# Edge groups in another order, with the scores combined in slices during the score stage

### What is the reference?

```python
xn = layernorm(x)                                  # [2500, 512]
h_e, h_r = xn @ W_e[h], xn @ W_r[h]                # 8 heads of 64
diff  = h_r[dst] - h_r[src]
score = s_src[src] + s_dst[dst] + diff @ a_dif + abs(diff) @ a_abs + (h_r[src] * h_r[dst]) @ a_prd
alpha = leaky_relu(score, 0.2)                     # [80000, 8]
att   = softmax of alpha over the edges with the same src, per head
gnn   = segment_sum(att * h_e[dst], src)           # [2500, 512]
x = x + gnn + mix(xn)                              # mix: attention over learned slices
x = x + ffn(layernorm(x))                          # top-1 of 8 experts and a shared one
```

### What does the change do?

The groups are taken in another order: the first group of each of the 16 pieces, then the second of each, and so on, 21 rounds ("rows") of 16 or 15 groups. The score array in DRAM is laid out by part, row, head and piece. When a row's scores are stored, SyncE loads its four parts back as slices of 256 columns, and VectorE adds them, applies the leaky step and runs the forward scan over the slice, between the steps of the score stage and carrying the scan on from the slice before. The index loads of ScalarE follow the order, so one load of four groups reads four separate pieces of 512 bytes. The keys are 16-bit integers in place of 32-bit, are fetched at the start of the score stage, and the reset marks are made there in four parts. The softmax keeps the backward scan, which takes the forward scan's result as its input, the exchange of the piece ends, and the rest in four stretches in place of three. `alpha` and `from_left` take the space of `x`, which is read a second time in the gather stage. The row buffers of both gathers are shared, and the first six groups of message rows are gathered in the softmax block.

```diff
...
+ROWS_OF_PIECES = [[(c, x) for c in range(CHUNKS) if c * PIECE_GROUPS + x < MAX_GROUPS] for x in range(PIECE_GROUPS)]
+ORDER = [one for row in ROWS_OF_PIECES for one in row]
+ROW_END = [sum(len(row) for row in ROWS_OF_PIECES[:x + 1]) for x in range(PIECE_GROUPS)]
...
+def stretches_of(n, size):
+    begin = n
+    while begin < n + size:
+        end = begin + 1
+        while end < n + size and ORDER[end][1] == ORDER[begin][1]:
+            end += 1
+        yield begin - n, end - begin, ORDER[begin]
+        begin = end
...
+                v.tensor_copy(source_16[:, :, :], source_of[:, :, :])
...
-        rows = [sb(f"rows_v{q}", [P, GROUP, EW]) for q in range(RING)]
+        assert len(rows) == RING
...
             return min(k * (SET_PAIRS + 1) + SET_PAIRS, USES - 1)
+        def stores_of(u):
+            k, left = divmod(u, SET_PAIRS + 1)
+            if left == SET_PAIRS or u == USES - 1:
+                return HEADS * len(list(stretches_of(k * SET, min(SET, MAX_GROUPS - k * SET))))
+            return PARTS * len(list(stretches_of(2 * (u - k), 2)))
...
         def stores_before(use):
-            return sum(HEADS if u % (SET_PAIRS + 1) == SET_PAIRS or u == USES - 1 else PARTS for u in range(use % BUFS, use, BUFS))
+            return sum(stores_of(u) for u in range(use % BUFS, use, BUFS))
...
+        def row_step(n):
+            for x in range(PIECE_GROUPS):
+                if n == min(ROW_END[x] - 1 + ROW_AFTER, MAX_GROUPS - 1 - 2 * (PIECE_GROUPS - 1 - x)):
+                    return x
+            return None
...
+            def wait_stores(uses):
+                for u in range(uses, uses + BUFS):
+                    sp.wait_ge(score_out[u % BUFS], 16 * stores_before(u))
+
+            def load_row(x, uses):
+                wait_stores(uses)
+                if x == PIECE_GROUPS - 1:
+                    sp.wait_ge(zeros_out, 16 * (PARTS + 1))
+                at_least(sp, rows_used, x)
+                for part, to in enumerate((alpha[:, x * GE:(x + 1) * GE], from_left[:, x * GE:(x + 1) * GE], other[0][:, :], other[1][:, :])):
+                    sp.dma_start(to, scores[part, x, :, :].rearrange("h (c e) -> (h c) e", e=GE)).then_inc(row_in, 16)
+
+            for h in range(HEADS):
+                fetch_keys(h)
+            sp.wait_ge(zeros_set, 1)
+            for part in range(PARTS + 1):
+                zero_part = scores[part, short_rows[0]:PIECE_GROUPS, :, (CHUNKS - 1) * GE:CHUNKS * GE].rearrange("x h e -> (x h) e")
+                sp.dma_start(zero_part, other[0][0:len(short_rows) * HEADS, :]).then_inc(zeros_out, 16)
+            sp.wait_ge(zeros_out, 16 * (PARTS + 1))
+            loaded = 0
             for n in range(MAX_GROUPS // 2):
                 u = use_of(n)
-                if n % KEYS_APART == KEYS_APART - 1 and n // KEYS_APART < HEADS:
-                    fetch_keys(n // KEYS_APART)
                 sp.wait_ge(score_kept, u + 1)
                 for c in range(PARTS):
-                    sp.dma_start(scores[c * HEADS:(c + 1) * HEADS, n * 2 * GE:(n + 1) * 2 * GE],
-                                 score[u % BUFS][c * STRIP:c * STRIP + HEADS, :]).then_inc(score_out[u % BUFS], 16)
+                    for i, size, (piece, x) in stretches_of(2 * n, 2):
+                        sp.dma_start(scores[c, x, :, piece * GE:(piece + size) * GE],
+                                     score[u % BUFS][c * STRIP:c * STRIP + HEADS, i * GE:(i + size) * GE]).then_inc(score_out[u % BUFS], 16)
                 if ends_set(2 * n + 1):
                     k = n // SET_PAIRS
...
                     sp.wait_ge(score_kept, u + 1)
                     for h in range(HEADS):
-                        sp.dma_start(scores[PARTS * HEADS + h, k * SET * GE:(k * SET + size) * GE].rearrange("(t e) -> t e", e=P),
-                                     score[u % BUFS][h * SET * GROUP:(h * SET + size) * GROUP, 0:P]).then_inc(score_out[u % BUFS], 16)
-            for u in range(USES, USES + BUFS):
-                sp.wait_ge(score_out[u % BUFS], 16 * stores_before(u))
-            sp.wait_ge(zeros_out, 16 * (GROUPS - MAX_GROUPS))
+                        for i, size, (piece, x) in stretches_of(k * SET, min(SET, MAX_GROUPS - k * SET)):
+                            row = h * SET * GROUP + i * GROUP
+                            sp.dma_start(scores[PARTS, x, h, piece * GE:(piece + size) * GE].rearrange("(t e) -> t e", e=P),
+                                         score[u % BUFS][row:row + size * GROUP, 0:P]).then_inc(score_out[u % BUFS], 16)
+                if loaded < PIECE_GROUPS - 1 and n * 2 + 1 >= -(-ROW_END[loaded] // SET) * SET + 3 and n * 2 + 1 < MAX_GROUPS - 1:
+                    last_set = (ROW_END[loaded] - 1) // SET
+                    load_row(loaded, use_of_terms(last_set) + 1)
+                    loaded += 1
+            while loaded < PIECE_GROUPS:
+                load_row(loaded, USES)
+                loaded += 1
...
                 for j in range(GROUP):
-                    tile = n * GROUP + j
+                    tile = group_at(n) * GROUP + j
                     nc.gpsimd.indirect_dma_start(rows[q][:, j, :], None, tab_v,
                                                  bass.IndirectOffsetOnAxis(ap=edge["dst"][:, tile:tile + 1], axis=0)).then_inc(gathered[q], 16)
...
@@ -1036,14 +1101,43 @@
                 ins = v.scalar_tensor_tensor(of_chunk[1], of_chunk[0], chunk_ratio[:, i:i + 1], of_chunk[1], ALU.mult, ALU.add)
                 ins.then_inc(z_set, 1)
-            in_turns(TURNS, ((5, multiply), (0, locate)), TURN)
+            def make_reset(n, q, turn):
+                step = n - RESETS_FROM
+                if 0 <= step < RESETS:
+                    if step == 0:
+                        dve.wait_ge(keys_in, 16 * 3 * HEADS)
+                    begin, end = step * RESET, min((step + 1) * RESET, PIECE + 1)
+                    link(v.tensor_tensor(reset[:, begin:end], keys[:, begin + 1:end + 1], keys[:, begin:end], ALU.not_equal))
+                    v.tensor_scalar(reset[:, begin:end], reset[:, begin:end], -BIG, None, ALU.mult).then_inc(resets_made, 1)
+
+            def add_row(x):
+                at = slice(x * GE, (x + 1) * GE)
+                one = alpha[:, at]
+                dve.wait_ge(row_in, 16 * (PARTS + 1) * (x + 1))
+                link(v.tensor_tensor(one, one, from_left[:, at], ALU.add))
+                link(v.tensor_tensor(one, one, other[0][:, :], ALU.add))
+                link(v.tensor_tensor(one, one, other[1][:, :], ALU.add))
+                link(v.scalar_tensor_tensor(one, one, 0.2, one, ALU.mult, ALU.max))
+                dve.wait_ge(resets_made, RESETS)
+                before = from_left[:, x * GE - 1:x * GE] if x > 0 else -BIG
+                link(v.tensor_tensor_scan(from_left[:, at], reset[:, at], one, before, ALU.add, ALU.max))
+                dve.sem_inc(rows_used, 1)
+
+            def add_rows(n, q, turn):
+                x = row_step(n)
+                if x is not None and x < PIECE_GROUPS - 1:
+                    add_row(x)
+
+            link = linker(dve, row_link)
+            in_turns(TURNS, ((5, multiply), (0, locate), (6, make_reset), (13, add_rows)), TURN)
+            add_row(PIECE_GROUPS - 1)
...
             def turn_differences(n, q, turn):
-                block_of[q] = pe.value_load(group_block[0:1, DS(n, 1)], min_val=0, max_val=NB - 1)
+                block_of[q] = pe.value_load(group_block[0:1, DS(group_at(n), 1)], min_val=0, max_val=NB - 1)
...
             def fetch_ids(n, q, turn):
                 if q % ID_GROUPS == 0:
                     at_least(act, located, (n - TURN + ID_GROUPS) // 2)
-                    act.dma_start(ids[q // ID_GROUPS][:, :], local_ids[DS(n, ID_GROUPS), :].rearrange("g x -> (g x)").partition_broadcast(L)).then_inc(ids_in[q // ID_GROUPS], 16)
+                    s = q // ID_GROUPS
+                    for i, size, (piece, x) in id_loads(n):
+                        of_row = local_ids.rearrange("(c x) e -> x c e", x=PIECE_GROUPS)[x, piece:piece + size, :]
+                        act.dma_start(ids[s][:, i * GE:(i + size) * GE].rearrange("p (c e) -> p c e", e=GE), of_row.partition_broadcast(L)).then_inc(ids_in[s], 16)
...
-        alpha, from_right, in_last = sb("alpha", [P, PIECE]), sb("from_right", [P, PIECE]), sb("in_last", [P, PIECE], BF16)
         own = keys[:, 1:PIECE + 1]
-        in_first = own.bitcast(F32)
+        highest = from_left
+        in_last, in_first = reset[:, 0:PIECE], own.bitcast(BF16)
         end_keys, nothing = sb("end_keys", [P, 2]), sb("nothing", [P, 1])
...
-        STRETCH = 4 * BATCH
+        STRETCH = 3 * BATCH
...
-            for k, part in enumerate(score_parts):
-                if k == 2:
-                    sp.wait_ge(scores_in[1], 16)
-                sp.dma_start(part, scores[k * HEADS:(k + 1) * HEADS, :].rearrange("h (c x) -> (h c) x", c=CHUNKS)).then_inc(scores_in[k], 16)
...
+        @block.gpsimd
+        def _(pool):
```

(115 more changed lines are left out.)

36 lines of the change are left out of this document (13 added, 23 removed).

### What does the profiler show before the change?

How to read it: one execution, slowest core, us unless ns; L and a number is a source line. 1 busy time by engine, 2 the same in 40 slices (tenths; PEclk the granted TensorE clock), 3 DMA queues, 4 the chain that set the end, 5 groups by cost and what they waited for, 6 DMA issues and landing times. The chain is left out here.

```text
span 2627.8 us, 44312 instructions
## 1 busy us (share of the span) xinstructions
PE 2244.5 (85%) x12782; PEld 1616.8 (62%) x12782; DVE 1926.3 (73%) x2911; ACT 1072.5 (41%) x2424; POOL 1599.2 (61%) x1551
## 2 busy tenths in 40 slices
PE   3898868999999999999960588888999888768897
PEld 3555547777777777777740466666666665554343
DVE  7799966777777777777778677877777777774222
ACT  1333324454545545454540444444444444423121
POOL 2233327777777777777730477777777777711343
PEclk7899989999999999999985799999999999989999
DMA  5111228888888888888852577777777777754342
GB/s 173 36 53 50 56 58 228 227 223 221 224 228 223 220 228 225 218 229 225 221 179 96 168 219 218 222 224 211 218 223 222 223 216 213 214 216 146 103 128 88
DMA packets 174359, 480.32 MB, mean 183 GB/s; under 512 B 38718, under 2 KB 57118, under 8 KB 172221
## 3 DMA queue, kind: packets, MB, share of 16 engines
q0 software_dynamic: 115920, 383.18, 52.7%
q1 hardware_dynamic: 44054, 68.54, 8.3%
q10 hardware_dynamic: 14166, 25.77, 3.3%
HBM read 433.89 MB, written 45.42 MB: 182 GB/s over the span
## 5 line engine op out<-in xcount | busy, mean ns | idle before, releaser
L1010 POOL DMA_INDIRECT rows_v<-target_rows,edge_dst x664 | 749.1, 1128 | 212.4 <-issue 163.7
L1311 POOL DMA_INDIRECT rows_e<-message_rows,edge_dst x664 | 632.2, 952 | 328.2 <-issue 191.6
L1403 PE MATMUL ps_sum<-messages,node_onehot 128*125 128x260 f32 x2656 | 646.6, 394 | 120.3 <-issue 62.8
L1403 PEld LDWEIGHTS ps_sum<-messages,node_onehot 128*125 128x125 f32 x2656 | 487.1, 190 | 284.2 <-issue 137.7
L1033 DVE SCALAR_TENSOR_TENSOR w_abs<-w_abs,corner 128x512 f32<-128x512 f32 x664 | 468.8, 748 | 199.0 <-ACT w_abs L1096 199.0
L1096 ACT ACTIVATE w_abs<-ps_w 128x1024 f32<-128x1024 f32 x332 | 340.1, 1024 | 481.2 <-PE ps_w L1057 477.8
L1057 PE MATMUL ps_w<-source_onehot_t,edge_space 125*128 125x256 bf16 x3984 | 491.0, 273 | 0.0
L1325 DVE TENSOR_TENSOR messages<-rows_e,ps_beside 128x1040 f32<-128x1040 f32 x332 | 409.1, 1232 | 78.3 <-DMA rows_e<-message_rows,edge_dst 77.2
L1057 PEld LDWEIGHTS ps_w<-source_onehot_t,edge_space 125*128 x3984 | 389.4, 98 | 43.5
L1052 PEld LDWEIGHTS ps_w<-ident,rows_v 128*128 128x128 f32 x2656 | 295.6, 141 | 122.7 <-issue 103.1
L1052 PE MATMUL ps_w<-ident,rows_v 128*128 128x128 f32 x2656 | 352.4, 276 | 17.2 <-DMA rows_v<-target_rows,edge_dst 17.2
(11 more groups left out here) (397 smaller groups left out, 2256.1 us busy)
## 6 DMA issues: line engine op xcount, KB each, us to landing
edge_ids<-local_ids ACTq DMA_DIRECT2D x83, 250.0 KB
rows_v<-target_rows,edge_dst POOLq DMA_INDIRECT x664
rows_e<-message_rows,edge_dst POOLq DMA_INDIRECT x664, 3.8
up_t<-in_up_dram SPq DMA_DIRECT2D x4, 2048.0 KB, 18.1
scores<-score SPq DMA_DIRECT2D x498, 16.0 KB
edge_space<-scores SPq DMA_DIRECT2D x2, 2688.0 KB, 12.1
scores<-score SPq DMA_DIRECT2D x328, 8.0 KB
message_rows<-row_e SPq DMA_DIRECT2D x20, 253.9 KB
```

The source lines that it names most:

```text
L1010: nc.gpsimd.indirect_dma_start(rows[q][:, j, :], None, tab_v, bass.IndirectOffsetOnAxis(ap=edge["dst"][:, tile:tile + 1], axis=0)).then_in ...
L1311: nc.gpsimd.indirect_dma_start(rows[q][:, j, :], None, tab_e, bass.IndirectOffsetOnAxis(ap=edge["dst"][:, tile:tile + 1], axis=0)).then_in ...
L1403: ins = nc.tensor.matmul(ps_sum[q % SUMS][:, half, 0:HALF], onehot[q % MARKS][:, j, :], messages[q % BUFS][:, j, half * HALF:(half + 1) * ...
```

### How fast was the old version?

| what | value |
|---|---|
| time, median of 3 (lowest to highest) | 2630.08 us (2626.53 to 2631.08) |
| the profiled execution's own span | 2627.8 us |
| TensorE (PE) busy | 2244.5 us, 85% |
| VectorE (DVE) busy | 1926.3 us, 73% |
| GpSimd (POOL) busy | 1599.2 us, 61% |
| ScalarE (ACT) busy | 1072.5 us, 41% |
| gathers of target rows (score stage) | 664, 1128 ns each on GpSimd |
| gathers of message rows (gather stage) | 664, 952 ns each on GpSimd |
| DMA queue share of 16 engines: gathers | 52.7% |
| DMA moved over the span | 480.32 MB, mean 183 GB/s |

### What was expected?

The prediction took TensorE to bound the score stage and one VectorE chain the softmax. It summed 2630 - 55 (softmax) + 6 (last slice) + 5 (late gathers) - 6 (gather stage) = 2580 us, range 2558 to 2606.

### What happened to the run time?

Run time stayed within half a per cent, down by 0.37%.

The changed kernel takes 2620.53 us (median of 5, 2619.82 to 2621.8) against 2630.08 us for the kernel before, a ratio of 0.9963 with a 95% interval of 0.9951 to 0.9975. It is 10 us faster where 50 us were forecast. The profiled execution has a span of 2619.4 us, 8.4 us less than before.

A forecast was written before the change was run, and what follows sets the result against it.

The forecast's parts named there:

- The softmax loses 55 us: Between score and gather stages: of a 101.7 us stretch hanging almost wholly on one VectorE chain, 47 us stay and 55 go.
- 6 us come back at the end of the score stage, for the last slice of scores: End of the score stage: storing, reading back, adding and scanning the last slice adds about 6 us.
- TensorE hardly notices the adding and scanning of score slices on VectorE: Score stage: slices take VectorE some 2.5 us in every 16 groups, against 9 us of slack there.
- Late gathers cost 5 us, as DMA goes to 0.92: Score stage: DMA's share rises from 0.84 towards 0.92, with 5 us allowed for gathers that come late.
- Two terms of 4 points each: Score stage: index loads in 512-byte pieces raise DMA's share by about 4 points, and slice loads add as much.
- The second reading of x, 5 MB, competes with the following gathers, so I count 6 us gained: Gather stage: fetching six groups ahead removes most of 8.5 us before the first product; with x's competition, 6 us gained.
- The gain from gathering the first six groups of message rows early: Gather stage: most of the 8.5 us between the first gather's issue and the first product goes.
- The outcome that the forecast named on the other side: Score stage: DMA at 0.92 falls behind, groups take 3.06 us instead of 2.86, 66 us lost, 2641 us; slower given 0.04.

### Why was the prediction right in direction and wrong in size?

The changed kernel took 2620.5 us, 10 us less than before, where 2580 us were forecast. The main cause of the small gain is the order of SyncE's loads at the start of the gather stage. The changed kernel reads x, 5 MB, a second time, and puts it first in the queue. The key tile that the mix layer needs after some 16 groups of edges stands behind it and was issued 65.9 us after the stage began. ScalarE waited 49.9 us for it, and since ScalarE also makes the node marks, TensorE stood still for 44.8 us, and then VectorE and GpSimd too. With the tile put ahead of x and the same bytes moved, the changed kernel took 2579.9 us and not 2620.5; with the second reading alone added to the kernel before, in front of the key tiles, that kernel took 36.6 us more.

- **The softmax loses 55 us.** Right in mechanism and nearly in size: 101.1 us became 49.4, a gain of 51.7. The forecast had 47 us left. In a kernel with no gathers beside it, the softmax takes 46.0 us. The rest is the two round trips through DRAM, for which VectorE waits 3.84 and 5.12 us beside gathers and 2.26 and 3.33 us alone, each time after a pass of 1.6 us that already runs during the trip. The forecast priced each trip at 4.6 us, read where nothing ran beside it, and moved the gathers in there without asking what they would meet.
- **6 us come back at the end of the score stage, for the last slice of scores.** Right: from TensorE's last head product to the softmax 12.05 us pass in place of 6.54, 5.5 more.
- **TensorE hardly notices the adding and scanning of score slices on VectorE.** Right: from 600 to 1300 us TensorE is busy for all 700 us, with 35 us more of VectorE beside it.
- **Late gathers cost 5 us, as DMA goes to 0.92.** Wrong in its cause. DMA's share in the steady score stage went from 0.84 to 0.86 only, and nothing was lost there. Two terms of 4 points each were too large. A 512-byte packet of the index loads took 30 ns and not the 45 ns taken from other small packets, which is 0.7 points (at 45 ns four times the packets would have been 5 points, not the 4 written); the score stores and slice loads together took 1.8 points more. The 10.7 us that the score stage did lose lie at its start: they are the 24 loads of keys now issued there, to which the forecast gives no price. With no key loads, and with the key tiles ahead of x, the kernel took 2569.9 us in place of 2579.9, and the score stage was back at the length that it had before the change (969.5 and 969.35 us). Fetching the keys one head at a time over the next eight pairs of groups gave nothing (2621.0 us against 2620.5); TensorE then started 7.4 us earlier and stopped later, 5.68 us of it at one wait for one-hot marks.
- **"The second reading of x, 5 MB, competes with the following gathers, so I count 6 us gained".** This step failed, and carries the miss: the gather stage did not gain 6 us but lost 26.3 (860.2 us in place of 833.9). The step treated the load as bandwidth that the gathers lack, and did not ask what stands behind it in SyncE's queue. Without any second reading the kernel took 2582.0 us, no less than with x behind the key tiles (2579.9), so its bandwidth costs nothing that can be measured; its place in one queue cost 40.6 us. The gain from gathering the first six groups of message rows early was in turn set too low. GpSimd sets the pace of the gather stage: 664 issues, each 0.95 us and 0.30 us between, are 830 us, of the 833.9 us before. By that, the twelve issues moved into the softmax are worth up to 15 us and not only the wait for the first rows. Putting them back into the gather stage cost 11.7 us there and gave back 4.2 us in the softmax; the whole kernel took 10.1 us more by the medians.

The outcome that the forecast named on the other side, DMA falling behind in the score stage until the kernel takes 2641 us, did not come either: TensorE was busy without a gap there.

With the hole out of the way, the 2580 us of the forecast and the 2579.9 us measured agree by luck, because errors nearly cancel. In the trace of that kernel the softmax gained 4 us less than forecast and the start of the score stage lost 6 us more, against 7 us more gained by the gathers ahead.

The Trainium skill, page "DMA: Bandwidth & Descriptors", section "Queues, rings and completion order", says that the sync queue has one ring on each DMA engine and that descriptors are consumed in ring order. The trace agrees as far as it goes: with three key tiles issued ahead of x ScalarE went on, and with the same tiles issued behind x it waited 49.9 us. But the order in the rings can account only for the 18.0 us between the issue of the tile and its arrival; the 65.9 us before that passed before SyncE had issued the tile at all.

### What carries over to other kernels?

A load that nobody needs soon still delays all that is issued behind it on the same queue: when a change adds a large load, list what stands behind it in that queue and when each of these is first needed, and issue by need, large ones cut and put between. When a wait list shows every engine waiting for another, follow it to the one that waits for a DMA. And small loads near a stage's start can cost more than all the steady work that a change adds: here 10 us, both when issued at once and when spread over some 50 us, while in the kernel before, about 100 us apart, the same loads with twice the bytes left TensorE without a gap.

### What did the runs show of the hardware that was not expected?

- SyncE itself was held up while it issued: the four loads of x took 53.98 us to issue in the stage with gathers running, where the first issues of a stage, before and with the key tiles ahead, take 0.3 to 0.4 us each. Over 1430 to 1500 us this queue had 17.5% of the DMA engines and the gathers' 47.3%, so the engines were not full. What held the issues up was not tried.
- A gather issued on GpSimd beside VectorE's 11.36 us scan took 11.84 us in place of 0.95, and it ended 0.75 us after the scan. With the gathers put back into the gather stage, the first of them took 0.94 us and the scan the same 11.36. The Trainium skill, page "SBUF — State Buffer", section "SBUF: two separate sides", says that VectorE and GpSimd share one port pair, held for a whole instruction, and names VectorE operations with two inputs in SBUF among those that take it, against a GpSimd operation that reads SBUF. The traces agree with it: the scan reads two tiles in SBUF and the gather its row numbers, and the scan had started 0.27 us earlier.
- The 24 key loads, 1.3 MB in all, cost 10.0 us by the medians when issued at once, and spreading them over eight pairs of groups gained nothing. Between 392 and 422 us their queue took 25.2% of the DMA engines' time in place of 2.2%, and 1037 packets of gathered rows arrived in place of 1690. Why so few bytes take so much of the engines was not tried.
